# A four-layer gated decoder block on one core: pieces of its second attention, third attention and expert layers in another order and on other engines

## The chip, the cores and the metric

The kernel runs on one core of a Trainium2 chip (trn2). The metric is the device time of one execution in microseconds; 750.49 us is the median of three runs of the kernel before (750.19 to 751.78).

## What is computed

Input `x` is 4 sequences of 256 tokens with 128 features, with a context `ctx` of the same shape. Four layers follow, each a cross attention and a feed-forward, both gated and added to `x`; the attentions are of different kinds:

```python
x = x + tanh(g_xattn[l]) * xattn_l(layernorm(x), ctx, ctx)     # l = 0..3
x = x + tanh(g_ffn[l])   * ffn_l(layernorm(x))
```

The parts that the change touches are these (cut):

```python
# att1: attention among the 16 heads of one token (8 features each), causal in the head index
scores = einsum('bsqd,bskd->bsqk', qh, kh) / sqrt(8); scores = where(tril, scores, -1e18)
out = einsum('bsqk,bskd->bsqd', softmax(scores), vh)
# ffn1: 6 experts, sigmoid router, best 2, and a shared expert
# att2: gated linear attention with 4 heads, then a norm of each head
var = mean(h ** 2, -1); h = h * rsqrt(var + 1e-6) * (1 + rms_scale)
# att3: 16 heads; q and k are rotated and scaled by position, causal decay, a norm of each head, a gate, out_w
# ffn3 = 4 layers of 4 experts, softmax router, best 2 (moe0 to moe3)
xe = xhat * ln_g[e] + ln_b[e]; h = gelu(xe @ w1[e] + b1[e]); y_e = h @ w2[e] + b2[e]
z = sum_e comb[:, e] * (z + y_e)
```

## The kernel before

The 1,024 tokens lie in two halves of 512 (two sequences each), four tiles of 128 tokens in a half. Tokens are on the partitions for norms, routers, residuals and the sums over experts (DVE), features are on the partitions for matmuls (PE). Most matmuls are in float32. ACT copies or activates what PE leaves in the banks of PSUM. POOL computes reciprocal roots for every norm (`rsqrt`, line 605: a power of -0.5), half of att1's score products and the experts' biases. SP issues all large DMAs.

The work of each half is cut into named steps: `att1.1: s5` is step s5 of attention 1 for half 1. The long string ORDER at line 66 lists all steps in one order, written out by hand. Each engine's program is a loop over this list, and of each step it issues only what is its own. So every engine works strictly in the listed order, and a semaphore wait holds all that is listed behind it on that engine. A function `plan` (line 171) walks the same list and deals out the eight PSUM banks in rings: "a" (drained by ACT), "d" (by DVE), "s" and "o". From ffn1.1 on "a" has three banks, "d" three, "s" and "o" one each; from `moe0.1: head` on "a" has four, "d" two and "o" two.

**att1.** A score is a sum over the 8 features of two heads. For each distance dl between heads (0 to 15), one product of the normed `x` with a shifted `ctx` gives the scores of all heads at that distance, and DVE sums it by eights (line 1445). For half 0, POOL makes 11 of the products (line 657) and DVE itself those of `OWN_DISTANCES` (line 1439). For half 1, POOL makes all 16 (steps x0 to x15) and DVE sums them in s0 to s15. `distance_scores` begins with a fill of the 128x1024 scores with -1e30 on DVE (line 1435). Then follow the maximum and the subtraction (`scores`, lines 1761 and 1762), the exponential on ACT (line 807, listed in ACT's loop in `ffn0.1: body2` for half 0), and on DVE the sum, the reciprocal and the scaling (lines 1765 to 1767, in `scores` for half 0 and in `soft` for half 1). `weighted` multiplies `ctx` with the weights of each distance into seven buffers in turn (DVE, line 1456), and PE adds the 16 products up with an identity as weights. For half 0 that is step body1, for half 1 the steps v0 to v15. body2 adds the gated sum to `x` (line 1428) straight from PSUM, and `tail` is the layer norm for the next part.

**ffn1 and ffn2.** `hx` turns the normed input with PE, and ACT drains it into XT. `hl` is the router's matmul, t0 to t3 the choice of the best two on DVE. u0, u1, ... are the two matmuls of an expert (ACT's Silu of the one, DVE's product with the other, line 1806). y0, y1, ... are the second matmuls, added up by DVE (line 1821). n0 to n3 are the norm that follows, in pieces (lines 1626 to 1635).

**att2.** `hg` makes the gate rows; `flog` on ACT takes Abs, Exp and Ln, with table loads; g0 to g5 on DVE run two scans over them, and `cols` on PE turns the result. `mv0` and `mv1` divide the values of two heads each (lines 1497 to 1501). m0 to m2 square, sum and scale for the norm of the heads, POOL takes the power over 16 columns, and m3 to m5 scale and add to `x` (lines 1526, 1530 and 1428).

**att3 and moe.** `k` and `hq` make the keys and queries: two matmuls each on PE, then the rotation on DVE and a split into three bfloat16 parts (`xpos`, lines 1857 to 1872). From these SP restacks k6 and q6 with six DMAs each, k first. `v` is the values' matmul, `gate` a Silu, `vc` centres the values. `off` and `diag` are the scores (masked by DVE at line 1887), `ret` the values, `tok` the way back to tokens. rn3 to rn7 are the norm of the heads, with a square root on ACT in rn5. px and pl are the projection, and p0 to p6 residual and norms: p4 hands two powers to POOL, p5 writes the experts' normed input, p6 a second normed copy. In a moe layer `head` turns the input with PE, ACT drains it to `turned`, and DVE makes the inputs of experts 0 and 1 (line 1923, in `head`, or in `xe0` for moe0.0). `lg` is the router, `wt` its weights, h00 to h33 are the first matmuls (block c of expert e is `h`e c, Gelu on ACT), y0 to y3 the second. `zc` scales the old value, `bias` waits for POOL's weighted biases.

Of the kernel before, what the change touches and what calls it, by code (L numbers as in the profile page):

```python
# [67 lines left out]
ffn0.0: tail att1.0: scores ffn0.1: body2 att1.0: body1 body2 tail ffn1.0: hx ffn0.1: tail att1.1: x0 ffn1.0: hl t0  # L68
t1 att1.1: x1 x2 x3 s0 x4 ffn1.0: u0 t2 u1 y0 att1.1: s1 x5 s2 x6 s3 x7 s4 x8 ffn1.0: u2 y1 u3 y2 u4 att1.1: s5 x9
s6 x10 s7 x11 s8 x12 s9 x13 s10 x14 s11 x15 ffn1.0: y3 u5 att1.1: s12 s13 s14 ffn1.0: y4 u6 att1.1: s15 scores  # L70
# [7 lines left out]
y0 att2.1: m2 m3 ffn2.0: u4 u5 att2.1: m4 ffn2.0: y1 u6 u7 att2.1: m5 ffn2.0: y2 att2.1: n0 n1 n2 ffn2.0: u8 att2.1:
n3 ffn2.0: u9 y3 u10 ffn2.1: hx ffn2.0: u11 y4 u12 ffn2.1: hl t0 ffn2.0: u13 y5 att3.0: k ffn2.0: u14 u15 y6 ffn2.1:
t1 ffn2.0: y7 last n0 n1 n2 ffn2.1: u0 t2 ffn2.0: n3 ffn2.1: u1 u2 u3 t3 att3.0: hx ffn2.1: y0 u4 att3.0: hq v hg  # L80
ffn2.1: u5 y1 u6 u7 y2 att3.0: gate vc ffn2.1: u8 u9 att3.0: off0 diag0 diag1 ffn2.1: y3 att3.0: off1 diag2 ffn2.1:
u10 att3.0: diag3 ret0 off2 diag4 diag5 ret1 ffn2.1: u11 att3.0: tok0 off3 diag6 diag7 ret2 ffn2.1: y4 att3.0: off4
# [2021 lines left out]
```

## Time and profile before

| | before |
|---|---|
| median of 3 runs | 750.49 us (750.19 to 751.78) |
| the profiled execution's own time | 749.63 us |
| its span | 747.8 us |
| PE busy, PE weight loads | 657.0 us (88%), 461.1 us (62%) |
| DVE, ACT, POOL busy | 475.6 us (64%), 290.5 us (39%), 133.0 us (18%) |
| granted PE clock, mean | 0.929 of full speed |

The span runs from the first to the last instruction; the execution's own time is 1.8 us longer. A busy PE is not PE at its peak, since matmuls are pipelined, and the same matmul is busy for longer where the granted clock is 0.50. Each float32 matmul shows as two passes.

### The profile page before, as it was taken

Reading aid. Unit: us, or ns where it says so; the run is one execution under the profiler, and the core shown is the slowest. Engines: PE = TensorE matmul, PEld = TensorE weight load, DVE = VectorE, ACT = ScalarE, POOL = GpSimd, SP = SyncE. Lnnn points to the kernel's source line nnn. Section 1 sums busy time; section 2 is a strip of 40 time slices with the busy share of each in tenths; the row PEclk is TensorE's granted clock in tenths of the full one; section 3 lists DMA queues with packets and bytes.
Section 4 is the critical chain, followed back from the end, with each engine's and each line's share of the span. In section 5 each row is a group of like instructions: output and inputs, shape, how many; then the busy total and the mean of one; then the engine's idle time right before and its main releaser. Section 6 shows DMA issues by size and latency. Waiting matters only on the chain.

```text
span 747.8 us, 11941 instructions
## 1 busy us (share of the span) xinstructions
PE 657.0 (88%) x4626; PEld 461.1 (62%) x4626; DVE 475.6 (64%) x1362; ACT 290.5 (39%) x531; POOL 133.0 (18%) x145
## 2 busy tenths in 40 slices
PE   4679989899876789489999996897799999999997
PEld 2677767575643455355656663566477667766766
DVE  5456778517689756646787658936892585584632
ACT  1347767434022066333212331632532443344341
POOL 4300001005042100101000001310350044042510
PEclk9758999999978889779999997999799999999999
DMA  4640004040000000400011001200000300200000
GB/s 132 161 92 2 1 2 159 18 209 1 0 1 0 1 0 1 168 1 1 1 42 43 2 1 65 77 2 1 1 1 1 113 1 18 97 1 1 2 15 14
DMA packets 12008, 27.07 MB, mean 36 GB/s; under 512 B 816, under 2 KB 10288, under 8 KB 10800
## 3 DMA queue, kind: packets, MB, share of 16 engines
q1 hardware_dynamic: 11808, 26.17, 10.9%
q8 instruction: 37, 0.61, 0.3%
q10 hardware_dynamic: 144, 0.13, 0.1%
q14 instruction: 19, 0.16, 0.1%
HBM read 19.38 MB, written 0.52 MB: 27 GB/s over the span
## 4 chain that ended last, share of the span: by engine, by line
PE 74%; DVE 16%; ACT 3%; issue 2%; POOL 1%; DMA 1%; SPq 1%; DVEq 0%; ACTq 0%
PE bank L879 74%; DVE V L1340 3%; POOL RS L608 1%; DVE arena L1821 1%; DVE st L1333 1%; DVE arena L1923 1%; DVE W_scratch L1966 1%; DMA er<-W_scratch 1%; DVE base L1984 1%; ACT hidden L716 1%; DVE X L1428 1%; DMA X<-x_dram 0%; ACT XT L716 0%; SPq L528 0%; DVE XN L1635 0%
## 5 line engine op out<-in xcount | busy, mean ns | idle before, releaser
L716 ACT ACTIVATE hidden<-bank,small 128x512 f32<-128x512 f32 x154 | 105.6, 687 | 127.6 <-PE bank L879 127.5
L879 PE MATMUL bank<-arena 128*128 128x512 f32 (+1 forms) x288 | 123.2, 569 | 3.1 <-issue 1.4
L879 PEld LDWEIGHTS bank<-arena,hidden 128*128 128x128 f32 x1024 | 117.9, 192 | 10.4 <-issue 9.3
L879 PE MATMUL bank<-arena,hidden 128*128 128x128 f32 x1024 | 118.5, 275 | 0.0
L608 POOL TENSOR_TENSOR RS<-VE,mhalf 128x4 f32<-128x4 f32 (+1 forms) x20 | 24.0, 1200 | 505.1 <-DVE VE L1631 259.0
L879 PE MATMUL bank<-XT,W_scratch 128*128 128x512 f32 x200 | 99.0, 633 | 0.0
L1966 DVE SCALAR_TENSOR_TENSOR W_scratch<-bank,comb,W_scratch 128x128 f32<-128x128 f32 x128 | 36.0, 344 | 76.5 <-PE bank L879 76.3
L879 PEld LDWEIGHTS bank<-arena 128*128 128x128 f32 (+1 forms) x288 | 49.8, 185 | 53.3 <-issue 48.2
L879 PEld LDWEIGHTS bank<-W_scratch,hidden 128*128 128x128 f32 x560 | 66.6, 192 | 19.1 <-issue 11.8
L879 PE MATMUL bank<-W_scratch,hidden 128*128 128x128 f32 x560 | 69.3, 277 | 5.9 <-DVE hidden L1806 2.9
L879 PEld LDWEIGHTS bank<-XT,W_scratch 128*128 128x128 f32 x200 | 37.5, 202 | 37.7 <-issue 33.0
L716 ACT ACTIVATE gated<-bank 128x512 f32<-128x512 f32 x46 | 27.3, 596 | 69.8 <-PE bank L879 64.7
L1806 DVE TENSOR_TENSOR hidden<-bank,gated 128x512 f32<-128x512 f32 x46 | 31.4, 689 | 22.2 <-PE bank L879 14.1
L879 PE MATMUL bank<-small,hidden 128*128 128x128 f32 x256 | 38.5, 285 | 4.8 <-ACT hidden L716 1.6
L1821 DVE SCALAR_TENSOR_TENSOR arena<-bank,comb,arena 128x128 f32<-128x128 f32 x104 | 29.2, 343 | 13.6 <-PE bank L879 13.3
L879 PEld LDWEIGHTS bank<-small,hidden 128*128 128x128 f32 x256 | 27.9, 142 | 15.4 <-issue 12.0
L765 ACT ACTIVATE hidden<-bank,negmax 128x128 f32<-128x128 f32 x64 | 23.6, 369 | 21.2 <-DVE negmax L1704 21.2
L879 PE MATMUL bank<-q,er 49*128 49x32 bf16 (+1 forms) x512 | 22.0, 259 | 10.0 <-DMA er<-W_scratch 6.8
L766 ACT ACTIVATE hidden<-bank,negmax 128x256 f32<-128x256 f32 x64 | 30.5, 477 | 0.0
L1923 DVE TENSOR_SCALAR arena<-turned,small 128x512 f32<-128x512 f32 x32 | 25.7, 830 | 5.2 <-PE bank L879 3.4
L716 ACT ACTIVATE XT<-bank 128x512 f32<-128x512 f32 x12 | 7.2, 596 | 55.2 <-PE bank L879 55.2
L879 PEld LDWEIGHTS bank<-q,er 49*128 49x128 bf16 x512 | 21.7, 121 | 10.3 <-issue 10.3
(242 smaller groups left out, 983.6 us busy)
## 6 DMA issues: line engine op xcount, KB each, us to landing
arena<-w_dram SPq DMA_DIRECT2D x4, 2048.0 KB, 7.9
W_scratch<-w_dram SPq DMA_DIRECT2D x1, 3072.0 KB, 10.0
q<-hidden SPq DMA_DIRECT2D x12, 128.0 KB
W_scratch<-w_dram SPq DMA_DIRECT2D x1, 1536.0 KB, 6.1
k<-W_scratch SPq DMA_DIRECT2D x12, 128.0 KB
q<-W_scratch SPq DMA_DIRECT2D x12, 128.0 KB
W_scratch<-w_dram SPq DMA_DIRECT2D x1, 1344.0 KB, 9.0
small<-small_dram SPq DMA_DIRECT2D x1, 1319.5 KB, 15.1
```

Source lines behind the costliest of these rows:

```text
L608: pool.tensor_tensor(RS[:, 0:n], VE[:, 0:n], mhalf[:, 0:n], ALU.pow).then_inc(rstd_ready, 1)
L716: act.activation(dst, src, func, **kw).then_inc(act_drained, 1)
L765: act.activation(pr_[:, 0:P], BANK[turn.bank][:, 0:P], ACT.Exp, bias=negmax[:, n % 4, 0:1])
L766: act.activation(pr_[:, P:3 * P], BANK[turn.bank][:, P:3 * P], ACT.Exp, bias=negmax[:, n % 4, 1:2]).then_inc(score_drained, 1)
L879: return pe.matmul(dst, lhsT, rhs, start=start, stop=stop, is_transpose=turn or None, skip_group_check=True)
L1333: last = dve.bn_stats(st6[:, t, :], src[:, t, :])
L1340: last = dve.tensor_scalar(dst[:, t, :], src[:, t, :], mv[:, t, 0:1], RS[:, t:t + 1], ALU.subtract, ALU.mult)
L1428: return dve.scalar_tensor_tensor(X[:, hf, tiles, :], src, TG[:, g:g + 1], X[:, hf, tiles, :], ALU.mult, ALU.add)
L1806: dve.tensor_tensor(hidden[:, e % 2, c, :], b_, gated[:, k % 2, :], ALU.mult).then_inc(dve_drained, 1)
L1821: last = dve.scalar_tensor_tensor(acc[:, t, :], y[:, t, :], w, acc[:, t, :], ALU.mult, ALU.add)
L1923: dve.tensor_scalar(xe[e % 2], turned[:, hf, :], sm("lng")[:, k:k + 1], sm("lnb")[:, k:k + 1], ALU.mult, ALU.add).then_inc(xe_ready[hf], 1)
L1966: last = dve.scalar_tensor_tensor(znew[:, t, :], BANK[turn.bank][:, t * D:(t + 1) * D], comb[:, t * E3 + e:t * E3 + e + 1], znew[:, t, :], ...
```

## The change

Steps change their place in the list, some get new names, and some work changes its engine.

- att1, half 0: a new step `pre` ahead of `ffn0.1: body2` makes the first seven weighted products, from exponentials that are not yet divided by their sum, and then the sum and the reciprocal; body1 makes the other nine. Both halves: the scaling of the weights (128x1024) is left out. body2 multiplies the result in PSUM by the reciprocals into `own`, and then adds that to `x`. In half 1 the sum and the reciprocal stand in body2.
- att1: the fill of the scores is on POOL, ahead of its first product, with a semaphore `scores_set`.
- `ffn1.1: hx` stands ahead of `att2.0: flog`.
- att2: the squares, sums and powers of heads 0 and 1 are a step `ma` behind mv0, those of heads 2 and 3 are m0 to m2. There are two powers of 8 columns on POOL in place of one of 16, with tiles VM and RM of their own. m3 and m4 of half 0 stand ahead of `att2.1: g1`.
- att3, half 1: PE's matmuls of `k`, `v` and `hq` stay steps of these names, the rotations on DVE are steps `kx` and `qx`. `att3.0: p5`, `moe0.0: head`, `att3.0: p6` and `moe0.0: xe0` stand ahead of `kx`; h00, h01, lg, hq and h02 ahead of `qx`. off0 to diag2 stand behind moe0.0's zc, xe3, y0 and h20 to h22.
- `moe1.0: head` stands ahead of `att3.1: rn3`, its first expert inputs (`xe0`) behind rn4, and its h00 and h01 ahead of px.

```diff
 ORDER, the changed stretches
-att1.0: scores ffn0.1: body2 att1.0: body1
+att1.0: scores pre ffn0.1: body2 att1.0: body1
-att2.0: hx hg flog g0 g1 g3 ffn1.1: hx att2.0: g4 ffn1.1: hl
+att2.0: hx hg ffn1.1: hx att2.0: flog g0 g1 g3 g4 ffn1.1: hl
-att2.0: out0 mv0 val0g1 val1g1 out1 mv1 m0 m1 m2 att2.1: hx hg flog g0 g1 att2.0: m3 att2.1: g3 att2.0: m4 att2.1: g4 g5
+att2.0: out0 mv0 ma val0g1 val1g1 out1 mv1 m0 m1 m2 att2.1: hx hg flog g0 att2.0: m3 m4 att2.1: g1 g3 g4 g5
-att2.1: out0 mv0 val0g1
+att2.1: out0 mv0 ma val0g1
-att3.1: hx k att3.0: p5 p6 moe0.0: xe0 att3.1: hq v moe0.0: head h00 h01 lg att3.1: hg moe0.0: wt h02 h03 h10 h11 xe2
-h12 att3.1: gate vc off0 diag0 diag1 off1 diag2 moe0.0: h13 zc xe3 y0 h20 h21 att3.1: diag3 moe0.0: h22 att3.1: ret0
+att3.1: hx k v att3.0: p5 moe0.0: head att3.0: p6 moe0.0: xe0 att3.1: kx moe0.0: h00 h01 lg att3.1: hq moe0.0: h02
+att3.1: qx moe0.0: wt h03 att3.1: hg moe0.0: h10 h11 xe2 h12 att3.1: gate vc moe0.0: h13 zc xe3 y0 h20 h21 h22
+att3.1: off0 diag0 diag1 off1 diag2 diag3 ret0
-att3.1: ret7 tok3 rn3 rn4 rn5 rn6 rn7 moe1.0: head lg att3.1: px pl p0 p1 p2 p3 p4 moe1.0: wt h00 h01 h02
+att3.1: ret7 tok3 moe1.0: head att3.1: rn3 rn4 moe1.0: xe0 att3.1: rn5 rn6 rn7 moe1.0: lg h00 h01 att3.1: px pl p0
+p1 p2 p3 p4 moe1.0: wt h02
...
 POOL
                         pool.wait_ge(norm_done[hf], NORM["att1"])
+                        pool.memset(sc1_of[hf], NEG).then_inc(scores_set, 1)
...
-                if (part, name) == ("m2", "att2"):
-                    rsqrt(T * MH)
+                if name == "att2" and part in ("ma", "m2"):
+                    cols_ = slice(2 * T * (part == "m2"), 2 * T * (1 + (part == "m2")))
+                    pool.wait_ge(var_ready, seen(var_ready))
+                    pool.tensor_tensor(RM[:, cols_], VM[:, cols_], mhalf[:, 0:2 * T], ALU.pow).then_inc(head_rstd, 1)
...
 DVE
                 if distances[0] == 0:
-                    settle(dve.memset(sc1, NEG))
+                    dve.wait_ge(scores_set, hf + 1)
...
+            def mlstm_squares(stage, g):
+                hs = slice(2 * g, 2 * g + 2)
+                w = 2 * T
+                if stage == 0:
+                    last = dve.tensor_tensor(msq[:, :, hs, :], mout[:, :, hs, :], mout[:, :, hs, :], ALU.mult)
+                elif stage == 1:
+                    begin()
+                    last = dve.tensor_reduce(VM[:, w * g:w * (g + 1)].rearrange("p (t h) -> p t h", t=T), msq[:, :, hs, :],
+                                             AX, ALU.add)
+                else:
+                    begin()
+                    dve.tensor_scalar(VM[:, w * g:w * (g + 1)], VM[:, w * g:w * (g + 1)], 1.0 / MD, 1e-6,
+                                      ALU.mult, ALU.add).then_inc(var_ready, 1)
                     last = dve.tensor_scalar(rms1[:, :], sm("rms"), 1.0, None, ALU.add)
...
-                    dve.wait_ge(rstd_ready, seen(rstd_ready))
-                    last = dve.tensor_tensor(mout, mout, bc(RS[:, 0:T * MH].rearrange("p (t h) -> p t h", t=T),
-                                                            [P, T, MH, MD], 3), ALU.mult)
+                    for g in range(2):
+                        dve.wait_ge(head_rstd, seen(head_rstd))
+                        last = dve.tensor_tensor(mout[:, :, 2 * g:2 * g + 2, :], mout[:, :, 2 * g:2 * g + 2, :],
+                                                 bc(RM[:, 2 * T * g:2 * T * (g + 1)].rearrange("p (t h) -> p t h", t=T),
+                                                    [P, T, 2, MD], 3), ALU.mult)
...
-                if part == "scores" and hf == 0 or part == "soft":
+                if part in ("pre", "soft"):
                     dve.wait_ge(expd1, seen(expd1))
+                if part == "pre":
+                    dve.wait_ge(act_filled, turns["ffn0", 1, "a", "masked", 1].filled)
+                    weighted(hf, range(len(prod1)))
+                if name == "att1" and part == "body1":
+                    weighted(hf, range(len(prod1), H))
+                if name == "att1" and (part == "pre" or part == "body2" and hf):
                     settle(dve.tensor_reduce(mx, sc1, AX, ALU.add))
                     settle(dve.reciprocal(mx, mx))
-                    settle(dve.tensor_tensor(sc1, sc1, bc(mx, [P, T, H, H], 3), ALU.mult))
-                if name == "att1" and part == "body1":
-                    weighted(hf, range(H))
                 if name == "att1" and part == "body2":
                     turn = at["s", "out"]
                     dve.wait_ge(score_filled, turn.filled)
-                    residual(name, hf, BANK[turn.bank].rearrange("p (t d) -> p t d", t=T)).then_inc(score_drained, 1)
+                    dve.tensor_tensor(own[:, :, :].rearrange("p t (h e) -> p t h e", e=HD),
+                                      BANK[turn.bank].rearrange("p (t h e) -> p t h e", t=T, e=HD),
+                                      bc(mx, [P, T, H, HD], 3), ALU.mult).then_inc(score_drained, 1)
                     dve.wait_ge(score_drained, turn.drained)
+                    settle(residual(name, hf, own))
...
-                if name == "att3" and part in ("k", "hq"):
+                if name == "att3" and part in (("kx", "qx") if hf else ("k", "hq")):
...
-                if (part == "head" and name[:3] == "moe" and (name, hf) != ("moe0", 0)) or part == "xe0":
+                if (part == "head" and name[:3] == "moe" and (name, hf) not in (("moe0", 0), ("moe1", 0))) or part == "xe0":
```

## Rows read from the trace of the kernel before

**Rows 1.** The chain that ended last, by engine (profile page, part 4).

```profile
PE 74%; DVE 16%; ACT 3%; issue 2%; POOL 1%; DMA 1%; SPq 1%; DVEq 0%; ACTq 0%
```

**Rows 2.** Stretches: length, busy us (count) of PE, PEld, DVE, ACT, POOL; PE clock; DMA.

```profile
310.10:327.00 16.90, 10.36 (x34) 6.83 (x36) 7.72 (x23) 6.01 (x13) 1.54 (x2) 0.50 0.11 48
460.62:489.49 28.87, 24.95 (x115) 14.49 (x113) 25.19 (x63) 13.41 (x19) 10.86 (x9) 0.89 0.28 84
...
543.10:742.80 199.70, 197.70 (x1166) 146.33 (x1165) 112.97 (x347) 75.54 (x115) 56.76 (x50) 1.00 0.07 23
```

**Rows 3.** Timeline of att1.0: start, duration, engine, line, operation, [idle before <- releaser].

```profile
175.89 0.69 DVE L1445 TENSOR_REDUCE arena<-W_scratch 128x64 f32<-128x512 f32 x1 [0.45 <-POOL W_scratch L657]
...
195.22 1.80 DVE L1456 TENSOR_TENSOR arena<-CX,arena 128x512 f32<-128x512 f32 x3
...
196.05 2.65 PE L879 MATMUL bank<-arena,small 128*128 128x512 f32 x6 [1.73 <-DVE arena L1456]
...
196.93 1.89 DVE L1456 TENSOR_TENSOR W_scratch<-CX,arena 128x416 f32<-128x416 f32 x4
```

**Rows 4.** Timeline: fills, and DVE's steps beside POOL's work.

```profile
212.42 1.08 DVE L1794 TENSOR_SCALAR lg<-lg 128x24 f32<-128x24 f32 x1
...
218.00 0.91 DVE L1435 MEMSET arena<- 128x1024 f32 x1 [0.28 <-DVE comb L1384]
...
254.23 1.11 DVE L1635 TENSOR_SCALAR XN<-X,mv,RS 128x128 f32<-128x128 f32 x4 [1.20 <-POOL RS L608]
...
258.57 0.99 POOL L691 MEMSET W_scratch<- 128x512 f32 x2
258.65 1.55 DVE L1340 TENSOR_SCALAR XN<-X,mv,RS 128x128 f32<-128x128 f32 x4 [1.12 <-POOL RS L608]
```

**Rows 5.** Timeline from att1.1's exponentials to ffn1.1's first hidden product.

```profile
240.85 1.22 DVE L1765 TENSOR_REDUCE sums<-arena 128x64 f32<-128x1024 f32 x1
242.11 0.55 DVE L1766 RECIPROCAL sums<-sums 128x64 f32<-128x64 f32 x1
242.70 1.22 DVE L1767 TENSOR_TENSOR arena<-arena,sums 128x1024 f32<-128x1024 f32 x1
...
244.79 4.54 PE L879 MATMUL bank<-arena,small 128*128 128x512 f32 x6 [7.51 <-DVE arena L1456]
...
263.84 1.87 PE L879 MATMUL bank<-small,XT 128*128 128x6 f32 x8 [2.92 <-ACT XT L716]
...
269.36 0.69 DVE L1806 TENSOR_TENSOR hidden<-bank,gated 128x512 f32<-128x512 f32 x1 [0.57 <-PE bank L879]
```

**Rows 6.** Timeline of att2: powers, DVE beside them, PE's wait for cols.

```profile
307.73 2.90 POOL L608 TENSOR_TENSOR RS<-VE,mhalf 128x16 f32<-128x16 f32 x1 [7.79 <-DVE VE L1521]
...
308.54 0.28 DVE L1466 TENSOR_SCALAR W_scratch<-W_scratch 8x256 f32<-8x256 f32 x1
...
312.04 0.69 DVE L1526 TENSOR_TENSOR arena<-arena,RS 128x512 f32<-128x512 f32 x1
...
315.77 1.84 PE L879 MATMUL bank<-small,W_scratch 8*128 8x8 f32 x8 [7.78 <-DVE W_scratch L1484]
...
536.01 2.01 POOL L666 TENSOR_TENSOR RS<-VE,mhalf 128x4 f32<-128x4 f32 x2 [14.18 <-DVE VE L1593]
```

**Rows 7.** Timeline of att3.1's first scores and values.

```profile
488.80 0.69 DVE L1887 TENSOR_TENSOR arena<-bank,small 128x512 f32<-128x512 f32 x1 [0.70 <-PE bank L879]
...
489.68 0.41 PE L879 MATMUL bank<-W_scratch,V 128*8 128x128 f32 x8
```

**Rows 8.** Timeline of moe1.0's first steps and moe0.1's transposes.

```profile
525.61 0.58 ACT L716 ACTIVATE turned<-bank 128x512 f32<-128x512 f32 x1
...
526.24 1.87 PE L879 MATMUL bank<-small,turned 128*128 128x4 f32 x8 [2.54 <-ACT turned L716]
...
532.54 8.42 PE L879 MATMUL bank<-arena 128*128 128x512 f32 x16
...
540.79 0.60 PE L879 MATMUL bank<-small,V 128*128 128x128 f32 x4
```

More of the change, by code:

```diff
@@ L67 @@
 att0.0: head body1 body2 tail att0.1: body2 ffn0.0: head body1 att0.1: tail ffn0.1: head ffn0.0: body2 ffn0.1: body1
[L68 to L70 removed]
+ffn0.0: tail att1.0: scores pre ffn0.1: body2 att1.0: body1 body2 tail ffn1.0: hx ffn0.1: tail att1.1: x0 ffn1.0: hl
@@ L78 @@
[L78 to L82, printed above, removed]
@@ L83 @@
-diag8 diag9 ret3 ffn2.1: u12 u13 att3.0: tok1 off5 diag10 diag11 ret4 ffn2.1: y5 u14 att3.0: off6 diag12 diag13 ret5
-ffn2.1: u15 att3.0: tok2 off7 diag14 diag15 ffn2.1: y6 att3.0: ret6 ret7 tok3 rn3 rn4 rn5 rn6 rn7 ffn2.1: y7 last n0
-n1 att3.0: px ffn2.1: n2 att3.0: pl p0 ffn2.1: n3 att3.0: p1 p2 p3 p4 att3.1: hx k att3.0: p5 p6 moe0.0: xe0 att3.1:
-hq v moe0.0: head h00 h01 lg att3.1: hg moe0.0: wt h02 h03 h10 h11 xe2 h12 att3.1: gate vc off0 diag0 diag1 off1
-diag2 moe0.0: h13 zc xe3 y0 h20 h21 att3.1: diag3 moe0.0: h22 att3.1: ret0 off2 diag4 diag5 moe0.0: h23 y1 h30
@@ L88 @@
-att3.1: ret1 moe0.0: h31 h32 h33 att3.1: tok0 off3 diag6 diag7 ret2 moe0.0: y2 bias att3.1: off4 diag8 diag9 ret3
-tok1 off5 diag10 diag11 ret4 off6 diag12 moe0.0: y3 last att3.1: diag13 ret5 tok2 off7 diag14 diag15 ret6 moe0.0:
-tail att3.1: ret7 tok3 rn3 rn4 rn5 rn6 rn7 moe1.0: head lg att3.1: px pl p0 p1 p2 p3 p4 moe1.0: wt h00 h01 h02 h03
-h10 h11 att3.1: p5 moe1.0: h12 att3.1: p6 moe1.0: h13 moe0.1: head lg moe1.0: bias y0 y1 moe0.1: wt moe1.0: xe2
-moe0.1: h00 h01 h02 h03 h10 h11 moe1.0: xe3 moe0.1: xe2 h12 h13 zc xe3 y0 h20 h21 h22 h23 y1 h30 h31 h32 h33 y2 bias
@@ L98 @@
-head moe2.1: h20 moe3.0: lg moe2.1: h21 h22 h23 moe3.0: wt moe2.1: y1 h30 h31 h32 h33 y2 y3 last moe3.0: h00 h01
-moe2.1: tail moe3.0: h02 h03 h10 h11 xe2 h12 h13 bias xe3 y0 moe3.1: head moe3.0: h20 moe3.1: lg moe3.0: h21 h22 h23
-moe3.1: wt moe3.0: y1 h30 h31 h32 h33 y2 y3 last moe3.1: h00 h01 h02 h03 h10 h11 xe2 h12 h13 bias xe3 y0 h20 h21 h22
-h23 y1 h30 h31 h32 h33 y2 y3 last
+out0 mv0 ma val0g1 val1g1 out1 mv1 m0 m1 m2 att2.1: hx hg flog g0 att2.0: m3 m4 att2.1: g1 g3 g4 g5 em cols rows0
@@ new lines @@
+u6 u7 y2 att3.0: gate vc ffn2.1: u8 u9 att3.0: off0 diag0 diag1 ffn2.1: y3 att3.0: off1 diag2 ffn2.1: u10 att3.0:
+diag3 ret0 off2 diag4 diag5 ret1 ffn2.1: u11 att3.0: tok0 off3 diag6 diag7 ret2 ffn2.1: y4 att3.0: off4 diag8 diag9
+ret3 ffn2.1: u12 u13 att3.0: tok1 off5 diag10 diag11 ret4 ffn2.1: y5 u14 att3.0: off6 diag12 diag13 ret5 ffn2.1: u15
+att3.0: tok2 off7 diag14 diag15 ffn2.1: y6 att3.0: ret6 ret7 tok3 rn3 rn4 rn5 rn6 rn7 ffn2.1: y7 last n0 n1 att3.0:
+px ffn2.1: n2 att3.0: pl p0 ffn2.1: n3 att3.0: p1 p2 p3 p4 att3.1: hx k v att3.0: p5 moe0.0: head att3.0: p6 moe0.0:
@@ new lines @@
+xe0 att3.1: kx moe0.0: h00 h01 lg att3.1: hq moe0.0: h02 att3.1: qx moe0.0: wt h03 att3.1: hg moe0.0: h10 h11 xe2
+h12 att3.1: gate vc moe0.0: h13 zc xe3 y0 h20 h21 h22 att3.1: off0 diag0 diag1 off1 diag2 diag3 ret0 off2 diag4
+diag5 moe0.0: h23 y1 h30 att3.1: ret1 moe0.0: h31 h32 h33 att3.1: tok0 off3 diag6 diag7 ret2 moe0.0: y2 bias att3.1:
+off4 diag8 diag9 ret3 tok1 off5 diag10 diag11 ret4 off6 diag12 moe0.0: y3 last att3.1: diag13 ret5 tok2 off7 diag14
+diag15 ret6 moe0.0: tail att3.1: ret7 tok3 moe1.0: head att3.1: rn3 rn4 moe1.0: xe0 att3.1: rn5 rn6 rn7 moe1.0: lg
@@ L102 @@
+h00 h01 h02 h03 h10 h11 xe2 h12 h13 bias xe3 y0 h20 h21 h22 h23 y1 h30 h31 h32 h33 y2 y3 last
 """
```

58 lines of the change are left out of this document (36 added, 22 removed).

## The prediction

> **What bounds the kernel now.** I read the chain of waits first: PE holds 74% of it and DVE 16% [rows 1]. So work removed beside PE is worth nothing while PE runs, and what counts are the stretches in which PE stands idle behind DVE, ACT or POOL. The timeline shows these, and all the moves lie in them: about 195 (PE waits 1.73 us for the first weighted values [rows 3]), 212 to 220, 237 to 245 (7.51) and 261 to 264 (2.92) [rows 5], 308 to 316 (7.78) [rows 6], 460 to 490 [rows 2, 7] and 523 to 541 [rows 8]. After 543 PE is busy 197.70 of 199.70 us at full clock [rows 2]: nothing is gained or given back there, so an earlier start of that stretch is an earlier end.
>
> **The parts, in order of time.** The sum stands against the profiled execution, 749.63 us with a span of 747.8; the median of the runs is 0.86 above it, and I carry the difference over to the median, 750.49.
>
> *A, att1.0.* The seven first products (`pre`) now run on DVE before the residual of ffn0.1, with unnormalised weights, so PE goes from ffn0's last matmul straight into the weighted sum: its wait of 1.73 [rows 3] goes. DVE pays for it ahead: the seven products take 3.6 us (1.80 for three and 1.89 for four, less their overlap [rows 3]), sum and reciprocal 1.8 [rows 5]. The fill of the scores moves from DVE to POOL, where it comes first, and DVE already waits for POOL's first product (0.45 [rows 3]): POOL's fills of 512 columns take 0.99 for two [rows 4], so scores and exponentials come about 1.0 later. DVE then reaches ffn0's residual near 195.6 instead of 194.4, and the eighth product near 196.4; PE wants it only after seven matmuls (2.65 for the first three [rows 3], some 5 in all), at 199, so that is covered; were PE's share shorter than DVE's 2, the difference would show. Added to the path is one multiply by the reciprocals out of PSUM, 0.69 (the same shape as in [rows 5], 269.36) and some 0.07 of waiting. **A: -1.73 + 0.76 = -1.0.** Bounds: 0 if the products come late, -1.7 if the multiply hid.
>
> *B, att1.1's scores.* DVE loses its fill, 0.91 [rows 4], just ahead of s0. But POOL's queue gets it in front of four products, and DVE's router steps are held by that queue: a clamp of 24 columns takes 1.08 there [rows 4]. Beside POOL's fills at 258.57 the normalisation takes 1.55 for four [rows 4], against 1.11 for the same four steps without a fill [rows 4], so a fill holds DVE too. The steps march with POOL's products, now one place further along: four steps end one POOL instruction later, 0.6 of the 0.9 is lost. **B: -0.35**, between 0 and -1.4 (if the fill holds nothing).
>
> *C, att1.1 to ffn1.1.* Sum, reciprocal and scaling (1.22 + 0.55 + 1.22 and gaps, 3.1 [rows 5]) leave the front of the value products, and PE's weighted sum starts 3.1 earlier. Of this, sum, reciprocal, multiply and a wait come back after n3, ahead of the residual: 1.22 + 0.55 + 0.69 + 0.2 = 2.7. So the second half's norm comes only 0.4 earlier. ffn1.1's transposes then run before the gates, so that logits follow at once instead of behind ACT's three gate steps and a table load (PE waits 2.92 [rows 5]). But ACT now drains the transposes (0.6) ahead of the gates: flog, g1, g3, g4 and, behind them on DVE's queue, the router come about 0.5 to 1 later, less the 0.4. The hidden product that waited 0.57 for PE [rows 5] now waits for the router and stays where it is; what PE gains is that the second gate pair is already done. **C: -0.8**, between 0 and -1.8.
>
> *D is below; E, att2's norm.* PE waits 7.78 until the gate rows are done [rows 6]; on DVE between g1 and g5 lie m3 and m4, 0.69 each with gaps [rows 6], because POOL's power over 16 columns takes 2.90 [rows 6]. Two powers of 8 columns, by the line through 1.01 for 4 (half of 2.01) and 2.90 for 16, take 1.6 each, an estimate. `ma` (half a square, half a sum, two small steps, 1.2) falls mostly into a pause of DVE before mv1; mv1 slips by some 0.4, the second power ends near 309.2, m3 and m4 near 310.4, before flog releases g1 at 311.3. **E: -1.45**; with powers of 2.90 each only -0.5. For att2.1 it is worth nothing: PE is busy with ffn2.
>
> A tensor_scalar of 256 columns on DVE took 0.28 inside POOL's power of 2.90 [rows 6], so the power does not hold DVE. The Trainium skill (SBUF — State Buffer, Who interferes with whom) has it that DVE and GpSimd share a port pair which the first of them keeps for the whole instruction; by that, `ma`'s power would hold mv1 as well. The fills of [rows 4] agree with it, the power does not.
>
> *D, expert inputs ahead of the keys.* p5 now needs only the first of POOL's two powers (1.01) and runs before the keys' rotation; v and moe0's transposes follow on PE (eight passes at half clock 1.87 [rows 8], then 0.6), ACT drains both (0.58 each [rows 8]), and the first expert input is ready near 466.3 instead of 469.9. PE's first experts, logits and queries move up by 3 to 4 us. DVE does not: in 460.62 to 489.49 it is busy 25.19 of 28.87 [rows 2], with the same instructions before and after. Of its 3.7 of pauses the waits for the keys' matmuls and for diag3 (0.70 [rows 7]) go; about 1.1 for the power and 1.5 for the drained transposes come. So DVE is through at the same time, near 489.5. The queries' rotation (kx, lg, then qx) ends 4 us later, SP sends its six DMAs as much later, still before PE comes to off0 near 484. PE gets xe2 near 481, is through h20 to h22 and the first score blocks near 485.3, and stands until diag0 is drained at 488; ret0 needs diag1, two products (0.69 each, less overlap [rows 7]) before DVE's end, and starts at 488.4 instead of 489.68 [rows 7]. **D: -1.2**, between -4 (DVE not the bound) and +1.
>
> *F, moe1's head ahead of the norm.* ACT drained moe1's transposes at 525.61, behind the square root for the norm; PE, which had turned them long before, waited 2.54 for it [rows 8]. Now ACT drains them at once, near 523.8, the expert inputs (1.0) go between rn4 and rn5, and PE does lg, h00 and h01 in that gap, at half clock until 529.6. att3.1's norm comes 1.0 later, px waits as long, but p0 stood behind the router on DVE anyway, so p5 slips by 0.1 to 1.0. Of the eight expert blocks (8.42 for 16 passes from 532.54 [rows 8]) six are left, and they run at full clock: moe0.1's transposes start when p5 is there, near 538.6, instead of 540.79 [rows 8]. ACT also loses a table load. **F: -2.1**, between -0.8 and -2.6.
>
> Sum: -1.0 - 0.35 - 0.8 - 1.45 - 1.2 - 2.1 = **-6.9**: 742.7 for the profiled execution, **743.6** for the median.
>
> **Rivals.** (1) PE's wait in D lets its clock fall. After waits of 2.92 and 7.51 the granted clock was 1.2 GHz, half of 2.4: six passes took 4.54 at 244.79 against 2.65 at 196.05 [rows 3, 5]. Such a spell costs 1.9: 745.5. For: the wait is 2.7. Against: ret0 and y1 follow without a pause. (2) *Slower:* the same fall, but lasting as from 310.1 to 327.0, 16.9 us at 0.50 [rows 2]; half of it, 8.4, is lost and the kernel takes 752. It decides from a spell of 13.8 us on. Against: that one had long pauses in it, and PE is fed from 488 on. (3) The power holds DVE: mv1's small steps wait until 306.9, gates and flog come 1.1 later, E shrinks to -0.35: 744.7. The 0.28 [rows 6] speaks against it. This is how the port rule of the Trainium skill (SBUF — State Buffer, Who interferes with whom) would act here. (4) ACT and DVE eat C and F: flog 1 us later and px, p5 1 us later, with the blocks at half clock: C 0, F -0.8, 745.7. (5) More: the fill does not hold DVE (B -1.4) and D runs 1.5 further ahead: 741. (6) The moves do not reach the path, since the late router or the late rotation takes each gain back: 750.5.
>
> **How the numbers follow.** Forecast 0.48; (1) 0.16, (2) 0.06, (3) 0.08, (4) 0.11, (5) 0.08, (6) 0.03. A measurement of this kernel tells about 0.2%, 1.5 us, from no change. Faster: 0.91; within: 0.03; slower: 0.06. The range takes in cases 1, 3, 4 and 5 with bounds of A and D about them: 740.5 to 747.8. It leaves out (2), (6) and the far ends of D.
>
> **What would show it.** Right: PE's waits before the weighted sums 0 and about 4.4 long; no fill by DVE; cols about 1.45 earlier against ffn1.1's norm; DVE, not PE, ahead of ret0; moe0.1's transposes some 2 us earlier against moe0.0's last block; after that a stretch of the same 199.7. Wrong: half clock after ret0; the router of ffn1.1 later than PE's second gate pair by over 2 us; an eighth product late in A; m3 after g1.

## The result and the profile after

The changed kernel took 746.24 us (median of 16 runs, 743.98 to 750.64); the kernel before, on the same chip, 749.86 (16 runs). The ratio over these runs is 0.9965, 95% interval 0.9948 to 0.9982, which makes 2.6 us of 750; the two medians lie 3.6 apart. The forecast was 6.9. The profiled execution took 746.02 us with a span of 744.2, against 749.63 and 747.8: this one pair of traces shows a gain of 3.6 and can be followed step by step.

Part 1 and part 4 of the page after, PE's busy time and the shares of the chain that ended last:

```profile
PE 657.2 (88%) x4626; PEld 461.6 (62%) x4626; DVE 475.4 (64%) x1370; ACT 288.8 (39%) x530; POOL 135.4 (18%) x149
...
PE 73%; DVE 17%; ACT 4%; issue 3%; POOL 1%; DMA 1%; SPq 1%; DVEq 0%; ACTq 0%
```

The chain is the same as in [rows 1]. The stretches, with the columns of [rows 2]:

```profile
310.10:317.00 6.90, 4.19 (x12) 3.07 (x13) 4.71 (x16) 1.33 (x2) 0.00 (x0) 0.57 0.02 7
...
482.00:492.00 10.00, 8.94 (x60) 6.84 (x61) 3.86 (x7) 1.28 (x2) 0.17 (x1) 0.50 0.01 2
...
543.10:740.40 197.30, 194.15 (x1135) 142.76 (x1133) 112.74 (x350) 75.18 (x115) 55.45 (x49) 1.00 0.06 24
```

The reader sees two changes of the granted clock that nothing in the diff names. The slow stretch (clock at 0.50) behind the second attention's gates, 16.9 us long in [rows 2], is over at 317. And from 482 to 492 the clock is 0.50, that is 1.2 GHz, where the kernel before had:

```profile
482.00:492.00 10.00, 10.00 (x83) 6.81 (x83) 7.65 (x15) 6.88 (x10) 5.88 (x5) 1.00 0.01 2
```

The parts A, B, C, E and F in the timeline after:

```profile
174.98 0.95 POOL L652 MEMSET arena<- 128x1024 f32 x1 [1.27 <-DVE XN L1346]
...
194.66 2.58 PE L885 MATMUL bank<-arena,small 128*128 128x512 f32 x6
...
202.46 0.69 DVE L1792 TENSOR_TENSOR W_scratch<-bank,sums 128x512 f32<-128x512 f32 x1 [1.59 <-PE bank L885]
...
240.38 5.14 PE L885 MATMUL bank<-arena,small 128*128 128x512 f32 x6 [4.40 <-DVE arena L1462]
245.32 3.10 PE L885 MATMUL bank<-W_scratch,small 128*128 128x416 f32 x8
...
251.87 1.21 DVE L1787 TENSOR_REDUCE sums<-arena 128x64 f32<-128x1024 f32 x1
253.12 0.55 DVE L1788 RECIPROCAL sums<-sums 128x64 f32<-128x64 f32 x1
253.70 0.69 DVE L1792 TENSOR_TENSOR W_scratch<-bank,sums 128x512 f32<-128x512 f32 x1
...
303.80 1.64 POOL L666 TENSOR_TENSOR RM<-VM,mhalf 128x8 f32<-128x8 f32 x1 [5.37 <-DVE VM L1527]
...
304.81 0.43 DVE L1520 TENSOR_TENSOR arena<-arena 128x256 f32<-128x256 f32 x1
...
312.81 1.84 PE L885 MATMUL bank<-small,W_scratch 8*128 8x8 f32 x8 [6.32 <-DVE W_scratch L1490]
...
522.27 1.48 PE L885 MATMUL bank<-small,turned 128*128 128x4 f32 x8 [0.69 <-ACT turned L722]
523.63 3.75 PE L885 MATMUL bank<-arena 128*128 128x512 f32 x4
...
527.54 1.11 PE L885 MATMUL bank<-small,arena 128*128 128x128 f32 x4 [0.16 <-DVE arena L1582]
...
537.24 0.60 PE L885 MATMUL bank<-small,V 128*128 128x128 f32 x4
```

PE goes into the weighted sum at 194.66 without a wait (1.73 in [rows 3]); its wait for the values is 4.40 (7.51 in [rows 5]), for the gate rows 6.32 (7.78 in [rows 6]), for moe1's drained transposes 0.69 (2.54 in [rows 8]). Part D, the same columns:

```profile
475.48 1.80 DVE L1936 TENSOR_TENSOR V<-V,arena 128x512 f32<-128x512 f32 x1
477.20 2.67 DVE L1975 TENSOR_SCALAR W_scratch<-XN,csum 128x128 f32<-128x128 f32 x4
479.90 1.15 DVE L1951 TENSOR_SCALAR arena<-turned,small 128x512 f32<-128x512 f32 x1
480.97 1.11 DVE L1994 SCALAR_TENSOR_TENSOR W_scratch<-bank,comb,W_scratch 128x128 f32<-128x128 f32 x4
482.12 1.29 DVE L1915 TENSOR_TENSOR W_scratch<-bank,small 128x512 f32<-128x512 f32 x2
...
478.23 1.27 PE L885 MATMUL bank<-q,k 48*128 48x128 bf16 x20 [0.43 <-DMA q<-W_scratch]
482.87 0.61 PE L885 MATMUL bank<-q,k 48*128 48x128 bf16 x4 [3.36 <-DVE W_scratch L1915]
483.67 0.61 PE L885 MATMUL bank<-W_scratch,V 128*8 128x128 f32 x8 [0.19 <-DVE W_scratch L1915]
...
488.32 5.50 PE L885 MATMUL bank<-arena,hidden 128*128 128x128 f32 x32
493.65 1.02 PE L885 MATMUL bank<-arena 128*128 128x512 f32 x2
```

PE is through with diag1 at 479.5 and waits 3.36 us until DVE, busy with the values' centring, zc, xe3 and y0, comes to the masks. ret0 starts at 483.67, 6.0 us ahead of [rows 7]. Then the clock is at half: the 32 products of y1 take 5.50 us, where the 32 of y0 at full clock took 3.73, and the first products of h30, at 493.65, are only 2.1 ahead of the kernel before:

```profile
495.76 1.02 PE L879 MATMUL bank<-arena 128*128 128x512 f32 x2
```

Where the 3.6 us of this pair came from, by the starts of the same instructions in both traces (the last column is after minus before, less what the mark above it had):

```
mark                                       before   after   part: forecast  trace
statistics ahead of A                      170.63   171.13
statistics of att1.0's norm                204.71   203.97   A    -1.0     -1.24
ffn1.0's first hidden product (DVE)        219.55   218.24   B    -0.35    -0.57
statistics of ffn1.1's norm (n0)           297.36   295.85   C    -0.8     -0.20
PE's products for cols                     315.77   312.81   E    -1.45    -1.45
statistics of att2.1's norm (n0)           360.52   354.99   clock  -      -2.57
statistics in p2 of att3.0                 459.07   453.54   none          0.00
statistics in rn3 of att3.1                519.25   517.14   D    -1.2     +3.42
moe0.1's transposes on PE                  540.79   537.24   F    -2.1     -1.44
```

From there both kernels run alike: the span ends 3.6 earlier. The trace began 0.50 later, ahead of A.

### The profile page after: what moved, and what is told of

Same layout as the page of the kernel before. It is cut to its first block, busy times and chain, and to the rows that moved or that the text cites. A ratio compares the mean times of both kernels' runs of the same rounds, so it can differ in the third digit from the quotient of the medians.

```text
span 744.2 us, 11954 instructions
## 1 busy us (share of the span) xinstructions
PE 657.2 (88%) x4626; PEld 461.6 (62%) x4626; DVE 475.4 (64%) x1370; ACT 288.8 (39%) x530; POOL 135.4 (18%) x149
## 4 chain that ended last, share of the span: by engine, by line
PE 73%; DVE 17%; ACT 4%; issue 3%; POOL 1%; DMA 1%; SPq 1%; DVEq 0%; ACTq 0%
PE bank L885 73%; DVE V L1346 3%; POOL RS L611 1%; DVE arena L1843 1%; DVE arena L1951 1%; DVE W_scratch L1994 1%; DVE st L1339 1%; DMA er<-W_scratch 1%; DVE base L2012 1%; ACT hidden L722 1%; DMA X<-x_dram 1%; DVE X L1434 1%; ACT XT L722 0%; SPq L531 0%; DVE hidden L1828 0%
## 5 line engine op out<-in xcount | busy, mean ns | idle before, releaser
L885 PEld LDWEIGHTS bank<-arena,hidden 128*128 128x128 f32 x1024 | 119.8, 194 | 10.9 <-issue 9.9
L885 PE MATMUL bank<-arena,hidden 128*128 128x128 f32 x1024 | 120.3, 278 | 0.0
L611 POOL TENSOR_TENSOR RS<-VE,mhalf 128x4 f32<-128x4 f32 x18 | 18.2, 1010 | 469.5 <-DVE VE L1646 258.0
```

The source lines that it names most:

```text
L611: pool.tensor_tensor(RS[:, 0:n], VE[:, 0:n], mhalf[:, 0:n], ALU.pow).then_inc(rstd_ready, 1)
L885: return pe.matmul(dst, lhsT, rhs, start=start, stop=stop, is_transpose=turn or None, skip_group_check=True)
```

## The experiments

Theory T: part D costs time, because DVE reaches the masks late, PE waits ahead of diag3, and the granted clock falls behind that wait. Rival R: D gives its 1.2 us, and the missing time lies in other parts.

**1. D undone.**

```diff
-att3.1: hx k v ... xe0 att3.1: kx ... lg att3.1: hq ... qx ... zc xe3 y0 h20 h21 h22 att3.1: off0 diag0 ...
+att3.1: hx k ... xe0 att3.1: hq v ... vc off0 diag0 diag1 off1 diag2 moe0.0: h13 zc xe3 y0 h20 h21 att3.1: diag3 ...
-if name == "att3" and part in (("kx", "qx") if hf else ("k", "hq")):
+if name == "att3" and part in ("k", "hq"):
```

> The changed kernel with one part undone: the keys' and queries' arithmetic, the expert inputs and the masks of the second half's third attention go back to the places that they had before. Theory T: this part costs time, because PE's wait of 3.36 us ahead of diag3 is followed by a granted clock of 0.50 from 481.9 to 492, which the kernel before did not have there. Between ret0 (6.0 us ahead of before) and the first product of h30 (2.1 us ahead) 3.9 us were lost, and the part gained about 0.5 up to ret0, so it costs 3.4 in all: without it the median is near 742.8 (0.9906 of before), PE's longest wait between 475 and 490 is about 0.7 us, and the granted clock stays at 1.00 there. Rival R, the forecast's term: the part gains 1.2 us, and the missing time lies in other parts: without it 747.4 (0.9967 to 0.997 of before).

Measured: 744.37 us, ratio 0.9934 (0.9913 to 0.9955). PE's longest wait between 475 and 490 is 0.43, and the granted clock from 478 to 492 is 1.00. The interval leaves out both numbers, T's by little: without D the kernel is 0.3% faster, not slower, though the two intervals overlap at their ends (0.9948 to 0.9955).

**2. D alone**, the same lines put into the kernel before.

> The kernel before with that one part alone. Theory T: PE waits 3 to 4 us ahead of diag3 here too, the granted clock falls to 0.50 behind it for some 10 us, and the median is 3.4 us above before, near 753.3 (1.0045). If the wait is there but the clock does not fall, T's link from the wait to the clock is wrong, and the time is near 749.4 (0.9993). Rival R: 1.2 us below before, 748.7 (0.9984).

Measured: 750.68, ratio 1.0016 (0.9999 to 1.0033). The wait and the fall are there, PE's timeline first and then the stretch:

```profile
484.63 1.27 PE L879 MATMUL bank<-q,k 48*128 48x128 bf16 x20 [0.67 <-DMA q<-W_scratch]
488.14 0.61 PE L879 MATMUL bank<-q,k 48*128 48x128 bf16 x4 [2.24 <-DVE W_scratch L1887]
```

```profile
488.00:495.00 7.00, 6.67 (x50) 4.59 (x50) 3.17 (x6) 1.28 (x2) 0.58 (x1) 0.51 0.01 2
```

Both numbers lie outside the interval, R's 0.9984 and T's 1.0045. The mechanism is T's, its size is not: the wait is shorter here (2.24), the slow stretch too (some 7 us), and so is the loss, 1.2 us by the ratio, which the interval does not quite tell from none.

**3. POOL's sum held back.** In the changed kernel POOL forms the weighted biases from 473.11 to 482.18, beside the DVE steps that PE waits for.

```diff
 pool.wait_ge(comb_ready, seen(comb_ready))
+if (l, hf) == (0, 0):
+    pool.wait_ge(dve_drained, turns["att3", 1, "d", "diag", 2].drained)
 weighted_bias(bias3[hf], 0)
```

> The changed kernel, with POOL's weighted sum of the experts' biases (seven additions and products from 473.11 to 482.18) held back until DVE has done the mask of diag2. In the changed kernel DVE's steps beside this sum were longer than elsewhere: the third step of the values' centring 1.80 against 0.69 us, the four products of zc 2.67 against 1.11 for the four of the same shape at 457.25, the expert input xe3 1.15 against 0.55: 3.3 us together. Theory T with POOL as the cause of the wait: these three return to 0.69, 1.11 and 0.55, the masks of diag0 and diag1 start near 479.4 in place of 482.12, PE's wait ahead of diag3 is under 1 us, the clock stays at 1.00, and the median is 3 to 4 us below the changed kernel, near 742.8. Rival: the wait is not POOL's doing; DVE's steps keep their lengths, the wait is over 3 us, and the time is that of the changed kernel, 746.2.

Measured: 742.45, ratio 0.9913 (0.989 to 0.9935), apart from the changed kernel's interval. Timeline of DVE and PE, then the stretch:

```profile
476.66 0.69 DVE L1938 TENSOR_TENSOR V<-V,arena 128x512 f32<-128x512 f32 x1
477.27 0.87 DVE L1977 TENSOR_SCALAR W_scratch<-XN,csum 128x128 f32<-128x128 f32 x4
478.17 0.55 DVE L1953 TENSOR_SCALAR arena<-turned,small 128x512 f32<-128x512 f32 x1
478.63 1.12 DVE L1996 SCALAR_TENSOR_TENSOR W_scratch<-bank,comb,W_scratch 128x128 f32<-128x128 f32 x4
...
481.17 0.40 PE L887 MATMUL bank<-q,k 48*128 48x128 bf16 x4 [0.19 <-DVE W_scratch L1917]
```

```profile
482.00:492.00 10.00, 10.00 (x101) 7.05 (x102) 3.31 (x8) 3.47 (x6) 7.95 (x7) 1.00 0.01 2
```

Without POOL beside them the three steps take 0.69, 0.87 and 0.55 in place of 1.80, 2.67 and 1.15; PE's wait is 0.19; the clock stays. So the wait needs POOL's sum, which no part of the change touches. It needs D's order as well. In the kernel before, the same sum ran beside the same steps (zc took 2.23), but three masks stood ahead of them:

```profile
483.05 0.68 DVE L1887 TENSOR_TENSOR arena<-bank,small 128x512 f32<-128x512 f32 x1
483.65 2.23 DVE L1947 TENSOR_SCALAR W_scratch<-XN,csum 128x128 f32<-128x128 f32 x4
```

The four sums of y0, which read PSUM, took 1.11 beside POOL and 1.12 here. The Trainium skill (SBUF — State Buffer, Who interferes with whom) has it that DVE and GpSimd lock a shared pair of ports against each other, and names DVE's steps with two inputs from SBUF among those that lock it; the centring (0.69 against 1.80) and y0 agree with that.

**4. Masks first**, on DVE alone:

```diff
-            for part, name, hf in steps:
+            order = list(steps)
+            cut = order.index(("zc", "moe0", 0))
+            later = order.index(("diag3", "att3", 1))
+            masks = [s for s in order[cut:later] if s[0] in ("xe3", "diag0", "diag1", "diag2")]
+            order[cut:later] = masks + [s for s in order[cut:later] if s not in masks]
+            for part, name, hf in order:
```

> The changed kernel, with DVE's order alone altered: xe3 and the masks of diag0, diag1 and diag2 ahead of zc and the sum y0 on DVE; PE's order, POOL's and ACT's stay. Theory T: the masks start when PE's products of diag0 and diag1 end, near 479.4, PE waits under 1.5 us ahead of diag3, the granted clock stays at 1.00 from 480 to 492, and the median is 3 to 4 us below the changed kernel, near 742.8. Rival: the clock falls at that place for another reason than this wait (what PE did before 478): the wait is short, the clock is 0.50 from 482 on, and the time is within 1.5 us of the changed kernel.

Measured: 743.25, ratio 0.9921 (0.9899 to 0.9942). The masks start at 479.40, PE waits 0.41 ahead of ret0 and 0.71 ahead of y1, and the granted clock is 1.00 from 478 to 492. Another way to the same end, with POOL's sum left where it was: the wait counts, not POOL as such.

**5. E alone** in the kernel before (`ma`, two powers of 8 columns, m3 and m4 ahead of g1).

> The kernel before with one part alone: the squares of the first two heads (ma) and the second attention's norm steps m3 and m4 ahead of the second half's g1. The forecast's term was 1.45 us, and the trace of the changed kernel shows cols 1.45 us earlier by this part. In the same trace the granted clock was 0.50 from about 311 to 317 only, against 310 to 327 before, and sc0g0 stood another 2.6 us earlier. Theory V: the part gives its 1.45 us and the length of the slow stretch behind it is not set by the part; the slow stretch has a length anywhere between 6 and 17 us from execution to execution, so the median is 1.5 to 2.5 below before (ratio 0.9967 to 0.998). Rival L: the shorter slow stretch belongs to the part; it is 6 us in this profile too, and the median is 4 us below before (0.9947).

Measured: 751.76, ratio 1.0027 (1.0006 to 1.0049), slower than either theory allowed. Yet its profile shows what the forecast said: PE waits 6.32 us for cols, not 7.78, and in this execution, the shortest of twelve, the slow stretch behind it lasts from 314 to 321. The mean granted clock over the runs was 0.925, against 0.929 before. Experiments 9, 11 and 12 go on with this.

**6. F alone.**

```diff
-tok3 rn3 rn4 rn5 rn6 rn7 moe1.0: head lg att3.1: px pl p0 p1 p2 p3 p4 moe1.0: wt h00 h01 h02 h03
+tok3 moe1.0: head att3.1: rn3 rn4 moe1.0: xe0 att3.1: rn5 rn6 rn7 moe1.0: lg h00 h01 att3.1: px ... moe1.0: wt h02 h03
```

> The kernel before with one part alone: the second layer's head (the turn of the first half's tokens) ahead of the norm rn3 to rn7, its expert inputs behind rn4 and its logits and first two hidden products ahead of the projection. The forecast's term was 2.1 us (0.9972 of before); the trace of the changed kernel shows 1.5 us between tok3 and the hidden products of the first layer's other half (0.998). A measurement between these two doesn't tell them apart by the time; the trace does: PE's hidden products of the other half at 1.5 or 2.1 us earlier against tok3 than in the kernel before.

Measured: 749.46, ratio 0.9978 (0.9959 to 0.9998). From the turn of the normed values to moe0.1's transposes PE takes 16.35 us (526.15 to 542.50), against 17.75 before and 16.31 in the changed kernel: 1.4, not 2.1.

**7. D undone and POOL's sum held back**, the lines of 1 and 3 together.

> The changed kernel with the keys', queries' and expert inputs' places undone (as in the first experiment) and POOL's weighted sum held back until the mask of diag2 (as in the third). Theory T: with the old places PE's longest wait between 475 and 490 was 0.43 us, so DVE's longer steps beside POOL's sum cost nothing there; holding the sum back gives nothing, and the time is that of the first experiment, 0.9934 of before. Then the third experiment's lead over the first, 0.2%, is what the part gives once PE does not wait. Rival: holding the sum back gives 1.5 us or more by itself (0.9915 or less), and the part gives nothing even without the wait.

Measured: 743.63, ratio 0.9905 (0.9879 to 0.993). The rival's number (0.9915 or less) is met, and T's 0.9934 lies just outside, though the intervals of 1 and 7 overlap from 0.9913 to 0.993. The traces are with T: from off0 on PE to rn3's statistics experiment 7 takes 38.52 us (479.77 to 518.29), experiment 1 takes 38.50 (480.38 to 518.88), so from there on the held-back sum gives nothing where PE has no long wait. Where the 2.2 us between the ratios come from is open. The ratios of 3 and 7 (0.9913 and 0.9905) show no gain of D beside a held-back sum.

**8. As 3, with the sum and the reciprocal of att1.1 behind v10.**

```diff
-if name == "att1" and (part == "pre" or part == "body2" and hf):
+if name == "att1" and part in ("pre", "v10"):
```

> The third experiment's kernel, with the second half's sum over the exponentials and its reciprocal behind DVE's product v10 in place of ahead of the scaling in body2. In the changed kernel these two stand at 251.87 and 253.12 (1.21 and 0.55 us) between XN and the scaling, while DVE waited for PE six times between 246 and 249.4. Theory C: they are why this part of the change gave 0.3 us where 0.8 were forecast; placed in DVE's waits they cost nothing, the scaling starts near 250 to 250.3 us in the third experiment's time, 1.8 us earlier, and the median is 1 to 1.8 us below the third experiment's (0.989 to 0.99 of before). Rival: the values' products on PE are put off by the same 1.8 us, or what follows waits for ACT's tables instead; the time stays at 0.9913.

Measured: 742.96, ratio 0.9902 (0.9874 to 0.993), not to be told from 3. In the trace the gain is there: from v0 to ffn1.1's first hidden product DVE takes 27.13 us (239.21 to 266.34), in experiment 3 28.77. But PE's timeline and the stretch behind it read:

```profile
478.23 1.27 PE L887 MATMUL bank<-q,k 48*128 48x128 bf16 x20 [0.58 <-DMA q<-W_scratch]
479.69 0.39 PE L887 MATMUL bank<-q,k 48*128 48x128 bf16 x4 [0.19 <-DVE W_scratch L1917]
...
484.37 5.61 PE L887 MATMUL bank<-arena,hidden 128*128 128x128 f32 x32
```

```profile
482.00:492.00 10.00, 10.00 (x67) 7.63 (x65) 2.42 (x6) 2.05 (x4) 6.93 (x7) 0.69 0.01 2
```

No wait over 0.58, and the clock fell all the same, from 481.7 to 488. The long wait is then not the only way into that fall.

**9. The changed kernel without E.**

> The changed kernel with the split norm of the second attention undone (one sum of squares over four heads, m3 and m4 in their old places). By the trace this part gives 1.45 us at cols in the changed kernel and 1.46 in the kernel that has it alone, but that kernel's median was 2 us above the kernel before, at a mean granted clock of 0.925 against 0.929 over the runs. Theory G: the 1.45 us is real, and which executions keep the clock is drawn anew with every change of the order; without the part the trace shows cols 1.45 us later, and the median is at or above the changed kernel's, 746.2 to 748.5 (0.9965 to 0.9985). Rival P: the part itself costs clock; without it the mean granted clock is 0.005 higher and the median is 744 or less (0.993).

Measured: 749.53, ratio 1.0004 (0.9981 to 1.0027); PE waits 7.78 for cols again and 3.14 ahead of diag3. Here E is worth 0.4%, more than its 1.45 us; against rival P.

**10. As 8, with the small products parted.**

```diff
-off0 diag0 diag1 off1 diag2 diag3 ret0 off2 diag4 diag5 moe0.0: h23 y1 h30
+off0 diag0 diag1 off1 diag2 moe0.0: h23 att3.1: diag3 moe0.0: y1 att3.1: ret0 off2 diag4 diag5 moe0.0: h30
```

> The eighth experiment's kernel, with two of the first half's steps placed between the small products of the second half's retention: h23 between diag2 and diag3, y1 between diag3 and ret0. In the eighth experiment PE waited no longer than 0.58 us between 478 and 482.5, and the granted clock still fell at 481.7, behind 4.3 us in which PE had only off0 to ret0 and off2 to diag5. In the kernel before, where such products never stood together for more than 2 us, it did not fall there. Theory S: small products side by side do the same as a wait; parted, the granted clock is 1.00 from 478 to 492, and the median is 2 us below the eighth's, near 741 (0.988). Rival: the fall comes and goes from execution to execution whatever stands there; this median is that of the eighth, 0.990, or above it, if y1 puts off ret0 by more than it fills.

Measured: 739.65, ratio 0.9866 (0.9842 to 0.989), clear of the changed kernel; the 0.988 that S gave is inside. PE, and the stretch:

```profile
479.89 1.13 PE L887 MATMUL bank<-arena 128*128 128x512 f32 x2
480.95 0.39 PE L887 MATMUL bank<-q,k 48*128 48x128 bf16 x4
481.28 3.84 PE L887 MATMUL bank<-arena,hidden 128*128 128x128 f32 x32
485.05 0.41 PE L887 MATMUL bank<-W_scratch,V 128*8 128x128 f32 x8
```

```profile
482.00:492.00 10.00, 10.00 (x107) 6.92 (x107) 2.76 (x9) 3.94 (x6) 7.41 (x7) 1.00 0.01 2
```

The clock holds, as S had it. But it held in the profiles of 3 and 4 too, where PE had these products together as in 8; S is not shown.

**11. As 10, without E** (the expectation takes it for 8 without E).

> The eighth experiment's kernel with the split norm of the second attention undone. Theory G: 1.45 us slower at cols by the trace, and 0 to 2 us slower by the median (0.990 to 0.993 of before). Rival P: the part costs clock; without it the mean granted clock is 0.005 higher than the eighth's 0.926, and the median is 1 us or more below it (0.9885).

Measured: 736.36, ratio 0.9837 (0.9804 to 0.987). The kernel that ran is not the eighth without E. It has experiment 10's order too, h23 ahead of diag3 and y1 ahead of ret0:

```profile
483.62 1.12 PE L886 MATMUL bank<-arena 128*128 128x512 f32 x2
484.67 0.39 PE L886 MATMUL bank<-q,k 48*128 48x128 bf16 x4
485.00 3.84 PE L886 MATMUL bank<-arena,hidden 128*128 128x128 f32 x32
```

So it differs from 8 in two parts, and the step from 8 (742.96) can't be put down to E. Only experiment 10 differs from it in E alone: against 10 the median is 3.3 us lower and the mean granted clock rose from 0.9325 to 0.939, while PE waits 7.78 for cols again. That is P's sign, the opposite of 9.

**12. As 10, without E: the kernel of 11 once more.** The two kernels are the same line by line, so this repeats 11.

> The tenth experiment's kernel (739.65) with the split norm of the second attention undone. With and without this part the medians were 742.96 and 736.36 around the eighth experiment's kernel, and 746.24 and 749.53 around the changed kernel: two opposite signs, while the trace gives the part 1.46 us every time. In the eleventh's runs five of six stood at a mean granted clock of 0.94 and the profiled one at 0.929. Theory G: the executions differ in which slow stretches they draw; the sign here is open, and what can be told is where the clock was kept: five of six executions like the eleventh's would put this median at 734 to 736 (0.980 to 0.982), and a profile of such an execution lacks at least one of the stretches near 204 to 216, 308 to 320, 450 to 460 and 515 to 528 that every profile so far had. Without the high clock: 1.46 above the tenth's, 741.1 (0.9885). Rival P, the part itself costs clock: the median is 737.5 or less and the mean clock at least 0.005 above the tenth's 0.9325.

Measured: 736.53, ratio 0.9829 (0.9802 to 0.9856), the lowest ratio of all; mean clock 0.940 against 0.9325 in 10. P's bounds are met; G's 734 to 736 is missed by 0.5. The profile lacks none of the named stretches. But those near 308 and 515 are over sooner than in experiment 10, and the short slow ones that follow each of them there, from 324 and from 532, are missing. Two pieces of experiment 10's profile, then the same of this one's:

```profile
317.00:328.00 11.00, 10.19 (x51) 6.06 (x50) 2.42 (x6) 3.19 (x9) 0.00 (x0) 0.68 0.01 2
...
532.00:535.00 3.00, 3.00 (x17) 3.00 (x16) 2.93 (x5) 0.00 (x0) 2.76 (x4) 0.53 0.00 0
```

```profile
317.00:328.00 11.00, 9.33 (x61) 6.21 (x60) 4.23 (x14) 4.55 (x13) 1.01 (x1) 0.96 0.01 2
...
532.00:535.00 3.00, 3.00 (x29) 3.00 (x28) 2.93 (x4) 0.00 (x0) 2.84 (x3) 1.00 0.00 0
```

So E does on the path what was forecast every time it was tried (PE's wait 6.32 against 7.78), and its effect on the whole kernel was +2.0, -2.9, +2.2 and +2.8 us (ratios of 5; of the changed kernel against 9; 10 against 11; 10 against 12, the same kernel as 11; each times 750). The mean clock goes the same way in all of them: lower where the kernel is slower. What in the order decides the clock is open.

## Why the prediction was right or wrong

**The step that failed is D.** Its DVE side was nearly right: DVE was the bound, PE stood ahead of diag3 (3.36 us, forecast 2.7), and ret0 came 0.5 earlier on D's account (6.0 ahead, 5.5 of it won before; forecast 1.2). What followed was argued away: rival 1 had the clock fall behind this wait, at 1.9 us and a chance of 0.16, "against: ret0 and y1 follow without a pause". They did follow, and the clock was 0.50 for 10 us; 3.9 us were lost between ret0 and h30. So rival 1, and with it the sign "half clock after ret0", came true at twice its price. The price, 1.9, was what the six passes at 244.79 lost, with which PE ran through the end of a slow stretch; behind D, PE was busy 8.94 of the 10 us. The trace before had a fit measure: with the wait of 2.54 in [rows 8] the clock was at 0.50 for some 10 us (525.1 to 535.3). D measured +3.4 in the trace, +2.3 us by the ratios of 1 and the changed kernel, +1.2 alone; experiments 3 and 4 take the wait away in two ways and get 3.3 to 3.9 us back. The prediction also had in hand that POOL is busy 10.86 us in this stretch [rows 2], and did not ask what that does to DVE's steps once the masks stand behind them.

What D is worth when the clock holds behind it shows in the stretch from p2 of att3.0 to rn3 of att3.1. It took 60.1 to 62.6 us in the five profiles without D (before, 1, 5, 6 and 7), 59.8 to 63.6 in the four with D in which the clock fell behind it (changed kernel, 2, 8 and 9), and 55.3 to 57.7 in the five with D in which it held (3, 4, 10, 11 and 12), with POOL, the masks or PE's order altered as well. That is 2.3 us or more in the traces, toward the far bound of -4. Part of it is clock too: all five profiles without D have a slow stretch of 3 to 10 us between 467 and 478 (before: from 470.5 to 473.9), and none of the nine with D has one there. The ratios show less, 1.0 to 1.6 us (4 and 3 against 1) and none against 7, so a gain of D over many executions is not shown.

**A, B and E were right** within 0.3 us of the trace: no wait ahead of the weighted sum, the fill's place on POOL, the two powers at 1.64 each (estimate 1.6). Rival 3 fell: a square with both inputs in SBUF took 0.43 inside POOL's power (304.81), and 0.42 without one (302.64), so the rule behind rival 3 did not act here.

**C was too large**: 0.20 for 0.8. The values' products ran longer at half clock (5.14 and 3.10, against 4.54 and 2.64), which took 1.06 of the earlier start, and the sum and reciprocal, which the forecast had counted, sit on the path between XN and the scaling; put behind v10 they give 1.6 in the trace of 8. **F was 1.44 for 2.1**: px came 0.78 later against the values' turn, and with it what follows, where the forecast had most of that covered. DVE reaches it behind the expert inputs, and PE ran four expert passes at half clock (3.75) in that gap, so it stood only 0.16 for DVE. Both stay inside the bounds that the prediction gave.

**Not foreseen at all** was the -2.57 behind E in this pair of traces: the clock came back at 317, not at 327. The profiles of the experiments speak for the execution and the whole order, not for E: with E the slow stretch there ended between 317 and 324 (in one, a second followed), without it between 317 and 330 (in two, a second followed). That the profiled 746.02 lies near rival 1's sum for it (742.7 and 1.9, 744.6) is in part luck: D lost more than that price, and this stretch gave 2.6 back.

Slower by rival 2 did not come: the slow stretch was 10 us, under the 13.8 from which it would have decided.

## What to carry to other kernels

When a step is moved so that PE will wait for another engine, price the wait and what the granted clock does behind it, and take the price from the longest slow stretch that the trace has behind a wait of that size. Then ask what runs beside the late engine: here a sum on POOL, first used at 505.17, cost DVE 3.5 us, and one wait on POOL's queue gave back 3.9 us by the ratios, more than any of the parts A to F gave in the trace. Before a gain is put down to one part, see that the two kernels differ in that part alone: 11 differs from 8 in two. Where runs of one kernel differ by several us, read a move's worth from the starts of its own instructions and from paired runs, and don't trust one profile's sum.
